# A wait for the landing of every sixth gather instead of GpSimd's waits for VectorE's masked picks

### What is the reference?

```python
messages = x[src] * edge_probs[:, None] * weight              # layer 0
out = jax.ops.segment_sum(messages, dst, num_segments=N_NODES)
...
xj = hx[edge_src]                                             # layer 1, twice
m = jnp.einsum('ei,eio->eo', xj, W)
agg = jax.ops.segment_sum(m, edge_dst, num_segments=n_nodes)
...
out = jax.ops.segment_sum(h[src] * alpha[:, :, None], dst, num_segments=N)   # layer 2, two GAT layers
...
s = jax.ops.segment_sum(x_src * mask[:, None], dst, num_segments=x.shape[0]) # layer 3, per edge type, two layers
```

### Which lines change?

The waits on `d_keep` are taken out. Instead, after gathers number 6, 12, 18, ... of a pass, counted across chunks, GpSimd waits on the same semaphore that VectorE uses (`l_gat`) until that gather's data has landed. The wait for a free half of the buffer (`d_gbfree`) stays.

```diff
-LEAD = 4
+BURST = 6
...
                     for i in range(TC - OFF[k]):
-                        kept = i * OFF[k] // (TC - OFF[k]) - LEAD
-                        if c >= 2 and i % 5 == 0 and kept > 0:
-                            pool.wait_ge(d_keep, PICK[k].call0 + c * OFF[k] + kept)
                         o = (c % 2) * TC * 36 + i * width
                         t = c * TC + i
                         pool.indirect_dma_start(gb[:, o:o + width], None, table, at(idx[:, t:t + 1])).then_inc(l_gat[k][c % 2], 16)
+                        if (c * (TC - OFF[k]) + i) % BURST == BURST - 1:
+                            pool.wait_ge(l_gat[k][c % 2], 16 * ((c // 2) * (TC - OFF[k]) + i + 1))
```

### Where does the old version spend its time?

The page is one execution under the profiler, slowest core; times in us unless marked ns, Lnnn a source line. Parts: engine busy times, 40 slices in busy tenths (PEclk is TensorE's granted clock), DMA queues, the critical chain, the costliest instruction groups (busy, mean ns, idle before and its releaser), DMA issues.

```text
span 31800.5 us, 351890 instructions
## 1 busy us (share of the span) xinstructions
PE 21488.0 (68%) x127422; PEld 13364.7 (42%) x127422; DVE 15414.4 (48%) x36526; ACT 3584.3 (11%) x8593; POOL 15750.1 (50%) x16226
## 2 busy tenths in 40 slices
PE   4556646777756777756777667777577776777775
PEld 3344434444434444434444322222355555333332
DVE  4445445555545555544666543333344444333333
ACT  4455540000000000000000000000000000000000
POOL 4444444455444454444555555555445555455555
PEclk7677767777767777767888768888677777788887
DMA  3233322222212222213343322222233332122221
GB/s 113 79 87 92 92 74 67 67 67 68 67 46 67 66 69 67 68 44 90 113 116 114 97 51 75 74 74 74 59 95 97 98 98 81 53 55 56 56 56 45
DMA packets 1305712, 2406.07 MB, mean 76 GB/s; under 512 B 382697, under 2 KB 723386, under 8 KB 1295546
## 3 DMA queue, kind: packets, MB, share of 16 engines
q1 hardware_dynamic: 782948, 2196.52, 21.0%
q0 software_dynamic: 519104, 185.62, 6.0%
q10 hardware_dynamic: 1942, 1.42, 0.0%
HBM read 1733.07 MB, written 649.10 MB: 75 GB/s over the span
## 4 chain that ended last, share of the span: by engine, by line
PE 48%; issue 22%; DVE 14%; another core or an unknown queue 12%; DVEq 3%; POOL 0%; DMA 0%; ACT 0%; ACTq 0%; SPq 0%; POOLq 0%
PE psB L783 39%; PE psB L853 5%; DVE Sb L1294 3%; DVE xT L1176 2%; DVE prod L1337 2%; DVE arena L1148 2%; DVE prod L1341 1%; PE psA L813 1%; PE psA L841 1%; PE psB L919 1%; DVEq L1181 1%; DVEq L1205 1%; DVEq L1291 1%; DVE sub L1182 0%
## 5 line engine op out<-in xcount | busy, mean ns | idle before, releaser
L783 PE MATMUL psB<-xp,arena 128*128 128x238 bf16 x56728 | 7979.5, 295 | 4349.2 <-issue 3861.1
L783 PEld LDWEIGHTS psB<-xp,arena 128*128 128x128 fp8e3 x56728 | 5867.4, 107 | 6606.0 <-issue 5591.0
L783 PE MATMUL psB<-ext,arena 128*128 128x308 bf16 (+1 forms) x19712 | 3888.8, 350 | 1441.0 <-issue 1359.8
L555 POOL DMA_INDIRECT gb<-tab3b,typi x2356 | 2263.0, 961 | 2335.8 <-DVE xT L1176 1460.6
L555 POOL DMA_INDIRECT gb<-tab1b,srci x2232 | 2233.7, 1001 | 2359.6 <-DVE xT L1176 1067.7
L555 POOL DMA_INDIRECT gb<-tab1a,srci x2232 | 2236.9, 1002 | 2303.8 <-DVE xT L1176 1072.5
L783 PEld LDWEIGHTS psB<-ext,arena 128*128 128x128 fp8e3 x19712 | 1991.2, 102 | 3279.9 <-issue 1940.6
L555 POOL DMA_INDIRECT gb<-tab2b,srci x2356 | 2228.7, 946 | 1887.0 <-DVE xT L1176 1124.0
L555 POOL DMA_INDIRECT gb<-in_x,srci x1984 | 1888.4, 952 | 2403.5 <-DVE xT L1176 1728.6
L555 POOL DMA_INDIRECT gb<-tab3a,typi x1984 | 1972.1, 994 | 2108.5 <-DVE xT L1176 1274.5
L853 PE MATMUL psB<-w2as,hid 64*128 64x256 f32 x12896 | 2361.3, 456 | 766.5 <-issue 442.1
(11 more groups left out here) (339 smaller groups left out, 20659.9 us busy)
## 6 DMA issues: line engine op xcount, KB each, us to landing
arena<-oh_d SPq DMA_DIRECT2D x2110, 448.0 KB
hid<-oh_d SPq DMA_DIRECT2D x700, 448.0 KB
oh_d<-arena SPq DMA_DIRECT2D x620, 448.0 KB
ext<-oh_d SPq DMA_DIRECT2D x290, 448.0 KB
S2a<-Sb SPq DMA_DIRECT2D x62, 1404.0 KB
S2b<-Sb SPq DMA_DIRECT2D x62, 884.0 KB
ext<-in_attrT SPq DMA_DIRECT2D x404, 128.0 KB
S3a<-Sb SPq DMA_DIRECT2D x62, 832.0 KB
```

The costliest lines, as they stand in the source:

```text
L555: pool.indirect_dma_start(gb[:, o:o + width], None, table, at(idx[:, t:t + 1])).then_inc(l_gat[k][c % 2], 16)
L783: m = pe.matmul(psB[b][:, o:o + pk.width], pk.onehot(n)[:, g, u * P:(u + 1) * P], pk.part(g).bitcast(BF16), start=g == 0, stop=g == PG - 1)
```

### What were the times without the change?

| | before |
|---|---|
| time, median of 3 runs | 21314.43 us (21314.41 to 21315.62) |
| span of the profiled execution | 31800.5 us |
| PE busy | 21488.0 us (68%), 127422 matmuls |
| DVE busy | 15414.4 us (48%) |
| POOL busy | 15750.1 us (50%), 16226 instructions |
| DMA queue of the gathers (q0) | 519104 packets, 185.62 MB, 6.0% of 16 engines |
| DMA queue of the loads and stores (q1) | 782948 packets, 2196.52 MB, 21.0% of 16 engines |

### What did the forecast say?

GpSimd's issue of gathers was taken to bound the kernel, at 21000 of 21314 us. Added waits, 2521 × 1.35 = 3400 us, less up to 300 us for removed waits, gave about 24400 us, range 23500 to 25700 us.

### Faster or slower?

Run time went up by 23.2%.

The changed kernel takes 26279.07 us (median of 4 runs, 26203.03 to 26331.11) against 21315.03 us before (also 4 runs): a ratio of 1.2325, 95% interval 1.2304 to 1.2346. That is 4964 us more, where 3090 us more had been forecast; the direction was right and the time lies 580 us above the range.

The account below looks back on a forecast made before the run.

Parts of the forecast that it names:

- GpSimd as the bound: In the seven passes, GpSimd's gather issue needs 15128 × 1.255 = 18990 us; with 2010 us outside, 21000 of 21314 us.
- the stretches outside the passes: From a pass's last gather to the next's first, before the first and after the last: another 2010 us.
- The credit for the waits taken out: In GpSimd's gather loop, removing the waits for masked picks saves at most some 300 us in a plain run.
- The price of a landing wait: After each sixth gather, 1.1 us on quiet queues, 1.3 to 1.6 us beside one-hot loads; 2521 × 1.35 = 3400 us.
- The other side: Picks on TensorE and VectorE set the pace, landing waits fall into idle time: near 21300 us; within 0.2%, chance 0.05.

### Why was the prediction right in direction and too small in size?

**The cause.** GpSimd issues the 15128 gathers of the seven passes one after the other, 0.945 us each (median) and 0.305 us apart, and sets the time. The change makes it stop 2513 times until the gather it has just issued has landed: 5933 us of idle time, 2.36 us a time instead of 0.305 us, or 5165 us more on the path that ends last. The kernel went from 21315.0 to 26279.1 us. With both kinds of wait left out the kernel takes 21300.4 us, with the same landing waits made one group of six later 21311.8 us. So neither the missing waits for the picks nor the act of waiting costs; the exposed landing does.

**GpSimd as the bound: right.** The prediction put gathers and the stretches outside the passes at 21000 of 21314 us, from instruction durations in a profiled execution that was half as long again as a plain one (31800.5 us). A kernel without either wait confirms the bound: its span is 21310.6 us, and 15051 of the gathers follow each other without a pause. That the sum came so near is in part luck. By the prediction's own rows the stretches outside the passes are 2235 us and not 2010 us (the 225 us before the first gather and after the last are missing), which would have made 21230 us. In the kernel without either wait they take only 1678 us, and the passes 19633 us instead of 18990 us: the mean gather holds GpSimd for 0.969 us, more than the median, as some two hundred gathers take over 1.5 us; 196 other indirect loads stand in the first pass; and there are 135 us of waits for a free half of the buffer. The two errors partly cancelled. The gathers' durations had survived the stretched profile (947 ns there, 944 ns in the plain one), the idle times had not: of 8912 us of waits for picks that the profile before showed, taking them out was worth 26 us.

**The credit for the waits taken out: too large, and of little weight.** Up to 300 us were allowed, as what was left of 21314 us beyond 21000 us; 26 us were measured. With the missing 225 us only some 84 us would have been left to credit.

**The price of a landing wait: this is the step that failed.** The prediction read 1.39 and 1.47 us from the repair after the last pass, where a single indirect transfer is waited for on idle queues, took 1.1 us as the extra there, and estimated 1.3 to 1.6 us beside one-hot loads, with no row of a loaded landing behind it; 2521 × 1.35 gave 3400 us. Measured were 2.055 us a wait, 5165 us in all. Two parts were too small. On a quiet queue a wait inside the passes idles 1.66 us, 1.35 us more than a plain gap, so already the quiet case costs the whole 1.35 us that had been allowed for the loaded one. And the traffic beside it adds 0.70 us on average (2.36 − 1.66 us), and 2.25 us where the other queue was busiest. Cutting the one-hot loads from 448 to 32 KB took 0.50 us from each wait of the passes that load them, and 1112 us from the time. Why a quiet gather inside a pass lands about 0.2 us later than the single one of the repair was not tested.

What the landing costs is in kind what the Trainium skill states in "DMA: Bandwidth & Descriptors", section "Anatomy of one DMA — SWDGE (gpsimd) path": a fixed cost of some 2 us a transfer, most of it the way from the last byte to the semaphore and not the setup. The trace here has 1.66 us from the end of the gather's instruction, or 2.6 us from its start, to the next gather where the other queue moves nothing, to either side of that figure. By the same page, section "Queues, rings and completion order", an engine serves its queues in turn, a packet at a time; the rise to 3.91 us beside busy loads agrees with that.

**The other side.** The rival was that TensorE and VectorE set the pace and the waits fall into idle time. It is excluded: with the change VectorE waits for gathers in every chunk of the passes read, and the loss is, to within a per cent, the sum of GpSimd's landing waits less the 120 us of waits for a free half of the buffer that fall away. TensorE's mean granted clock was lower with the change (0.845, against 0.924 without either wait), but TensorE has 2% of the chain of work that ended last.

### What carries over to other kernels?

An engine that paces a kernel by issuing small transfers should never wait for the one it has just issued: what it loses is not the transfer's length but the whole time to its landing, here 1.35 us on a quiet queue and 2.06 us on average, for each wait. A bound on what is in flight can be had for nothing if it waits for an older group (here the six before, 21311.8 us against 26279.1 us). A price of landing that was read from an idle stretch of the trace was too low here; look for the same transfer beside the loads that it will meet.

### What did the runs show of the hardware?

- One profiled execution had a span of 31800.5 us, of a kernel whose plain runs take 21315 us; that of the kernel without either wait had 21310.6 us. In the long one TensorE stood 7067 us before the matmuls of the picks where the profile shows nothing that it waited for (6456 times), in the changed kernel 464 us (445 times). Why is not known. Counts were the same, and the gathers' durations agreed within 0.5% (947 and 944 ns); those of TensorE did not, at 295 ns for a matmul of the picks with a mean granted clock of 0.774 and 272 ns with 0.924. So of a stretched profile the idle times and the matmuls are not to be carried over.
- A gather can take three times as long when VectorE scans two operands from SBUF. In the kernel before a gather issued at 7005.69 us took 2.97 us, and ended 0.8 us after the scans of line 1294, which read two operands from SBUF, had ended. The timeline of the kernel before:

```profile
7004.25 3.60 DVE L1294 TENSOR_TENSOR_SCAN Sb<-same,Sb,prod 128x52 f32<-128x52 f32 x16
7004.43 0.95 POOL L555 DMA_INDIRECT gb<-tab1a,srci  x1 [8.90 <-DVE prod L1343]
7005.69 2.97 POOL L555 DMA_INDIRECT gb<-tab1a,srci  x1 [0.30 <-issue]
```

  The maxima of 2976 to 2990 ns in pass 1 are of this kind in the kernels shown. In passes 1 and 2 of the kernel before 120 gathers took over 1.5 us, and each ended 0.80 to 0.82 us after the last of a chunk's sixteen scans (counted from the trace); a gather that started just after the first scan, as at 7004.43 us, kept its 0.95 us. In passes 3 and 4, whose scans read one operand from PSUM, no gather took more than 1.22 us. The Trainium skill, "GPSIMD Engine Reference", section "Specifications", says that GpSimd and VectorE share their interfaces to SBUF and contend when a VectorE instruction has two inputs there; this trace agrees, though no run changed the scans alone, and not every gather beside such scans is held.
